# Another order of the small products in two PSUM banks, and X + Y on ScalarE

### Which function is being tuned?

```
y = layernorm(x)                      # row by row: x * rstd + nmr
xn = rms(y, w_norm_in)
probs = softmax(silu(mean(xn) @ w1) @ w2 + b2)          # p_medium, p_full
ssm = scan(state = lam * state + (1 - lam) * xn)
a1, a2 = softmax(q1 k1' * sc), softmax(q2 k2' * sc)     # q, k, v = xn @ w
slr = ((a1 - slr_lam * a2) @ v) @ wo
mixed = ssm + (p_medium + p_full) * slr
mixed[last row] += p_full * softmax(xn[last] @ landmarks' / sqrt(d)) @ landmarks
out = y + rms(concat(mixed, xn) @ mix_w, w_norm_out)
published = (mean(out) @ compress) @ publish            # softmax over one element is 1
x = x + (out + 0.1 * published @ expand)
```

### What does the change do?

- The six preparation steps become eight. Steps 2 to 5 hold only the projections. The router's second product is step 6, the landmark product step 7; the softmax of the router is finished on VectorE (dve_share) before the first combination of the next batch.
- In step 0 ScalarE copies psS once for each half (xnT), and psS counts as free after that. xnTh and the input of the scan are then made from xnT in SBUF.
- The bus: compress and publish write to psS, in tiles 6 and 7, and expand comes in tile 0 of the next batch. In tiles 4, 6 and 7 PE waits for the copy of psS before it.
- X + Y is made by ScalarE as X * (rstd + 1) + nmr, a tile at a time, in place in X, behind tiles 1 and 3; GpSimd makes rstd + 1 and no longer adds.

```diff
-    STEPS = 6
+    STEPS = 8
...
+            nc.gpsimd.tensor_scalar(rstd1[:, q, :], rstd[:, q, :], 1.0, None, ALU.add).then_inc(root1_done, 1)
...
-        def pool_xr(pool, b):
-            pool.wait_ge(y_done, 2 * b + 2)
-            nc.gpsimd.tensor_tensor(x_of(b), x_of(b), Y[:, :, :], ALU.add).then_inc(xr_done, 1)
+        def act_xr(act, b, h):
+            act.wait_ge(y_done, 2 * b + h + 1)
+            act.wait_ge(root1_done, b + 1)
+            for t in range(4 * h, 4 * h + 4):
+                i = nc.scalar.activation(X[:, b * TT + t, :], X[:, b * TT + t, :], ACT.Identity,
+                                         scale=rstd1[:, b % 2, t:t + 1], bias=nmr[:, b % 2, t:t + 1])
+            i.then_inc(xr_done, 1)
...
             if step == 0:
-                pe.wait_ge(xTh_done, 2 * b + 2)
+                pe.wait_ge(xT_done, 2 * b + 2)
...
+            elif step == 6:
+                pe.wait_ge(r2_shift, b + 1)
+            elif step == 7:
+                pe.wait_ge(r3_done, b + 1)
...
+            elif step == 6:
+                pe.wait_ge(r1_done, b + 1)
+                nc.tensor.matmul(psS[:, 1, 0:3], silb[:, :], A["w2"][:, :], start=True, stop=True)
+                nc.tensor.matmul(psS[0:NL, 1, 8:9], arow[:, :], A["ones"][0:1, 0:1], start=True, stop=True).then_inc(r2_ready, 1)
+            elif step == 7:
+                pe.wait_ge(r2_shift, b + 1)
+                nc.tensor.matmul(psS[:, 1, 16:17], A["lm"][:, :], acol[:, :], start=True, stop=True).then_inc(r3_ready, 1)
...
                 for h in (0, 1):
-                    if h == 1 and step == 2:
-                        pe.wait_ge(r2_shift, b + 1)
-                    elif h == 1 and step == 3:
-                        pe.wait_ge(r3_done, b + 1)
...
                     nc.scalar.activation(xnT[:, b % 3, half(h)], psS[:, h, :], ACT.Copy, scale=A["w_in"][:, 0:1],
                                          accum_out=rsum[:, h:h + 1]).then_inc(xT_done, 1)
-                    nc.scalar.activation(ema_in[:, half(h)], psS[:, h, :], ACT.Copy,
-                                         scale=A["woml"][:, 0:1]).then_inc(ema_scaled, 1)
-                    if h == 0 and b >= 1:
-                        act.wait_ge(proj_ready, 8 * b)
-                    nc.scalar.activation(xnTh[:, half(h)], psS[:, h, :], ACT.Copy,
-                                         scale=A["w_in"][:, 0:1]).then_inc(xTh_done, 1)
+                act.wait_ge(xT_done, 2 * b + 2)
+                if b >= 1:
+                    act.wait_ge(proj_ready, 8 * b)
+                for h in (0, 1):
+                    nc.scalar.activation(xnTh[:, half(h)], xnT[:, b % 3, half(h)], ACT.Copy).then_inc(xTh_done, 1)
...
+                nc.scalar.activation(ema_in[:, :], xnT[:, b % 3, :], ACT.Copy, scale=A["oml"][:, 0:1]).then_inc(ema_scaled, 2)
...
+        def bus_bank(k, tail):
+            return psS[:, 0, :] if k in (1, 2) and not tail else psM
...
-                    if not tail:
-                        pe.wait_ge(o_done, PR * (b + 1) + 2)
-                    i = nc.tensor.matmul(psM[:, 0:1], A["compress"][:, :], busc[:, 0:1], start=True, stop=True)
+                    i = nc.tensor.matmul(bus_bank(k, tail)[:, 0:1], A["compress"][:, :], busc[:, 0:1], start=True, stop=True)
...
-                if b >= 1 and t in (4, 5, 6, 7):
-                    pe_bus(pe, b - 1, t - 4)
+                if b >= 1 and t in (4, 6, 7):
+                    pe.wait_ge(pt_done, n + 1)
+                    pe_bus(pe, b - 1, (4, 6, 7).index(t))
+                if b >= 2 and t == 0:
+                    pe_bus(pe, b - 2, 3)
...
+                if b + 1 < BATCH and t in (1, 3):
+                    act_xr(act, b + 1, t // 2)
```

More of the change, by code:

```diff
@@ L1014, in attention_phase @@
         rstd, rmsin, nmr = sb("rstd", [P, 2, TT]), sb("rmsin", [P, 2, TT]), sb("nmr", [P, 2, TT])
+        rstd1 = sb("rstd1", [P, 2, TT])
         tmp = sb("tmp", [P, TT])
@@ L1068, in attention_phase @@
         mix_ready, oc_done, o_done, sq_done = sem("mix_ready"), sem("oc_done"), sem("o_done"), sem("sq_done")
-        xr_done = sem("xr_done")
+        xr_done, root1_done = sem("xr_done"), sem("root1_done")
         ms_done, rr_done, o2_done = sem("ms_done"), sem("rr_done"), sem("o2_done")
@@ L1146, in pool_roots @@
                 pool.wait_ge(xn_done, 2 * b - 2)
+                pool.wait_ge(xr_done, 2 * b - 2)
             link(nc.gpsimd.tensor_scalar(tmp[:, :], var, LN_EPS, None, ALU.add))
@@ L1160, in act_y @@
                     act.wait_ge(v_ready, b)
-                    act.wait_ge(xr_done, b)
             for t in range(4 * h, 4 * h + 4):
@@ L1212, in pe_step @@
                 if step == 2:
[L1213 to L1216, removed]
                     pe.wait_ge(xTl_done, 2 * b + 2)
-                elif step == 3:
-                    pe.wait_ge(r2_done, b + 1)
-                    nc.tensor.matmul(psS[:, 1, 16:17], A["lm"][:, :], acol[:, :], start=True, stop=True).then_inc(r3_ready, 1)
                 lo, hi = A["wpL"][:, w * P:w * P + P], A["wpH"][:, w * P:w * P + P]
                 for h in (0, 1):
-                    if h == 1 and step == 2:
-                        pe.wait_ge(r2_shift, b + 1)
-                    elif h == 1 and step == 3:
-                        pe.wait_ge(r3_done, b + 1)
                     nc.tensor.matmul(psS[:, h, :], hi, xnTh[:, half(h)], start=True, stop=False)
@@ L1236, in act_step @@
                         act.wait_ge(r1_ready, b)
-                        act.wait_ge(ema_done, b)
-                        if b >= 4:
-                            act.wait_ge(flogits_ready, min(M.EARLY, b - 3))
                         if b >= 3:
@@ L1243, in act_step @@
                                          accum_out=rsum[:, h:h + 1]).then_inc(xT_done, 1)
-                    nc.scalar.activation(ema_in[:, half(h)], psS[:, h, :], ACT.Copy,
-                                         scale=A["woml"][:, 0:1]).then_inc(ema_scaled, 1)
-                    if h == 0 and b >= 1:
-                        act.wait_ge(proj_ready, 8 * b)
-                    nc.scalar.activation(xnTh[:, half(h)], psS[:, h, :], ACT.Copy,
-                                         scale=A["w_in"][:, 0:1]).then_inc(xTh_done, 1)
+                act.wait_ge(xT_done, 2 * b + 2)
[3 more added lines that the diff above has]
+                    nc.scalar.activation(xnTh[:, half(h)], xnT[:, b % 3, half(h)], ACT.Copy).then_inc(xTh_done, 1)
+                if b >= 1:
+                    act.wait_ge(ema_done, b)
+                if b >= 4:
+                    act.wait_ge(flogits_ready, min(M.EARLY, b - 3))
+                nc.scalar.activation(ema_in[:, :], xnT[:, b % 3, :], ACT.Copy, scale=A["oml"][:, 0:1]).then_inc(ema_scaled, 2)
             elif step == 1:
@@ L1255, in act_step @@
                                      accum_out=arcn[:, 1:2]).then_inc(arc_exp, 1)
-            else:
+            elif step == 6:
+                act.wait_ge(r2_shift, b + 1)
+                nc.scalar.activation(p3[:, 0:3], p3[:, 0:3], ACT.Exp, accum_out=p3[:, 3:4]).then_inc(r2_exp, 1)
+            elif step < 6:
                 for h in (0, 1):
-                    if h == 1 and step == 2:
-                        act.wait_ge(r2_shift, b + 1)
-                        nc.scalar.activation(p3[:, 0:3], p3[:, 0:3], ACT.Exp, accum_out=p3[:, 3:4]).then_inc(r2_exp, 1)
                     k = 8 * b + 2 * (step - 2) + h
@@ L1309, in dve_step @@
                 nc.vector.tensor_copy(ysum[:, b % 3:b % 3 + 1], psS[:, 0, TT * DH:TT * DH + 1]).then_inc(v_done, 1)
-            elif step == 2:
+            elif step == 6:
                 n[0] += 5
@@ L1316, in dve_step, with dve_share, link @@
                 nc.vector.tensor_scalar(p3[:, 0:3], p3[:, 0:3], p3[:, 4:5], None, ALU.subtract).then_inc(r2_shift, 1)
[L1317 to L1322, removed]
-            else:
[L1324 to L1328, removed]
+            elif step == 7:
+                dve.wait_ge(r3_ready, b + 1)
+                dve.wait_ge(ema_done, b + 1)
+                dve.wait_ge(r2_done, b + 1)
+                nc.vector.scalar_tensor_tensor(out=ssmT[:, b % 3, SEQ - 1:SEQ], in0=psS[:, 1, 16:17], scalar=p3[:, 2:3],
+                                               in1=ssmT[:, b % 3, SEQ - 1:SEQ], op0=ALU.mult, op1=ALU.add).then_inc(r3_done, 1)
+            else:
                 for h in (0, 1):
                     dve_proj(dve, b, step - 2, h)
+        def dve_share(dve, b):
+            n = [9 * b + 7]
+            def link(ins):
+                n[0] = n[0] + 1
+                ins.then_inc(rchain, 1)
+                dve.wait_ge(rchain, n[0])
+            dve.wait_ge(r2_exp, b + 1)
+            link(nc.vector.reciprocal(p3[:, 5:6], p3[:, 3:4]))
+            link(nc.vector.tensor_scalar(p3[:, 0:3], p3[:, 0:3], p3[:, 5:6], None, ALU.mult))
+            nc.vector.tensor_tensor(pl[:, b % 2:b % 2 + 1], p3[:, 1:2], p3[:, 2:3], ALU.add).then_inc(r2_done, 1)
         def pe_s(pe, n):
@@ L1418, in pe_mix @@
```

(49 more changed lines are left out.)

### What does the profiler show before the change?

How to read it: one execution, slowest core, us unless ns; L and a number is a source line. 1 busy time by engine, 2 the same in 40 slices (tenths; PEclk the granted TensorE clock), 3 DMA queues, 4 the chain that set the end, 5 groups by cost and what they waited for, 6 DMA issues and landing times. The chain is left out here.

```text
span 1699.8 us, 22416 instructions
## 1 busy us (share of the span) xinstructions
PE 1342.6 (79%) x6296; PEld 1020.6 (60%) x6296; DVE 1169.1 (69%) x2981; ACT 933.9 (55%) x2000; POOL 754.0 (44%) x712
## 2 busy tenths in 40 slices
PE   2159999899991578888888887887489999999960
PEld 2147777677771455655666565655367777777750
DVE  7858887566662467777688888787367777566632
ACT  3226666576761457557565656554046666676740
POOL 1774777644444122222124444325106777444444
PEclk9999999999996569879787878788789999999985
DMA  9865666766742000000001000000066666766628
GB/s 303 297 214 192 214 207 218 260 219 210 249 155 68 25 25 20 6 26 1 26 1 38 13 13 14 15 12 26 6 243 202 213 220 223 255 232 216 229 71 282
DMA packets 80603, 232.05 MB, mean 137 GB/s; under 512 B 15648, under 2 KB 32864, under 8 KB 69472
## 3 DMA queue, kind: packets, MB, share of 16 engines
q1 hardware_dynamic: 62304, 193.10, 34.4%
q0 software_dynamic: 18176, 37.52, 6.1%
HBM read 171.51 MB, written 59.06 MB: 136 GB/s over the span
## 5 line engine op out<-in xcount | busy, mean ns | idle before, releaser
L620 POOL DMA_INDIRECT ytok<-ffn_ysb,ffn_rowid x312 | 318.5, 1021 | 343.4 <-ACT ffn_ysb L460 271.8
L565 DVE TENSOR_TENSOR ffn_hl<-ffn_h,ffn_hh 128x512 fp32r<-128x512 f32 x312 | 215.8, 692 | 165.8 <-ACT ffn_hh L446 162.5
L446 ACT ACTIVATE ffn_hh<-ffn_h 128x512 fp32r<-128x512 f32 x312 | 197.2, 632 | 230.8 <-DVE ffn_h L560 228.3
L560 DVE TENSOR_TENSOR ffn_h<-ffn_rg,ffn_psU 128x512 f32<-128x512 f32 x312 | 212.8, 682 | 67.8 <-PE ffn_psU L324 51.1
L614 POOL DMA_INDIRECT xsort<-ffn_xnd,r_sidx x192 | 198.7, 1035 | 92.4 <-issue 57.9
L439 ACT ACTIVATE ffn_rg<-ffn_psG 128x512 f32<-128x512 f32 x312 | 184.4, 591 | 62.9 <-PE ffn_psG L324 61.4
L1356 ACT ACTIVATE at_Ex<-at_psE,at_nmax 128x1024 f32<-128x1024 f32 x128 | 142.4, 1114 | 62.4 <-DVE at_nmax L1348 62.3
L1348 DVE TENSOR_REDUCE at_nmax<-at_psE 128x1 f32<-128x1024 f32 x128 | 150.3, 1216 | 4.2 <-PE at_psE L1342 4.2
L1393 ACT ACTIVATE at_PT<-at_psS 128x1024 f32<-128x1024 f32 x64 | 65.5, 1023 | 146.8 <-PE at_psS L1385 146.7
L394 PE MATMUL ffn_psY<-ffn_hh,ffn_W 128*128 128x512 f32 x312 | 129.7, 416 | 16.0 <-ACT ffn_yTs L452 15.7
L322 PE MATMUL ffn_psG<-ffn_xsh,ffn_W 128*128 128x512 f32 x312 | 139.8, 448 | 0.0
(11 more groups left out here) (278 smaller groups left out, 2815.1 us busy)
## 6 DMA issues: line engine op xcount, KB each, us to landing
ffn_W<-wsplit SPq DMA_DIRECT2D x78, 1024.0 KB, 5.2
ffn_W<-wsplit SPq DMA_DIRECT2D x78, 512.0 KB, 4.1
ffn_xs<-xsort SPq DMA_DIRECT2D x78, 260.0 KB, 3.8
wsplit<-ffn_W SPq DMA_DIRECT2D x8, 1536.0 KB, 7.5
at_yy<-ytok SPq DMA_DIRECT2D x16, 512.0 KB, 4.3
ffn_ysb<-ytok SPq DMA_DIRECT2D x16, 512.0 KB, 7.3
ffn_ysb<-in_weights SPq DMA_DIRECT2D x8, 768.0 KB, 8.1
ytok<-ffn_ysb,ffn_rowid POOLq DMA_INDIRECT x312, 4.1
```

The costliest lines, as they stand in the source:

```text
L446: nc.scalar.activation(hh[:, i % 2, f, :], h[:, n % 2, :], ACT.Copy).then_inc(hh_done, 1)
L560: nc.vector.tensor_tensor(h[:, n % 2, :], rg[:, n % 2, :], psU[:, n % 2, 0:BLK], ALU.mult).then_inc(hid_done, 1)
L565: nc.vector.tensor_tensor(hl[:, i % 2, f, :], h[:, n % 2, :], hh[:, i % 2, f, :].bitcast(F32), ALU.subtract).then_inc(hl_done, 1)
L620: pool.indirect_dma_start(ytok, bass.IndirectOffsetOnAxis(ap=rowid[:, i, c:c + 1], axis=0), ysb[:, i % YR, c, :], None).then_inc(sent[i % ...
```

### How long did it take before?

| | us |
|---|---|
| median of 3 runs | 1708.51 (1707.14 to 1711.86) |
| profiled execution, own time | 1701.55 |
| span of its trace | 1699.8 |
| PE busy | 1342.6 (79%) |
| VectorE (DVE) busy | 1169.1 (69%) |
| ScalarE (ACT) busy | 933.9 (55%) |
| GpSimd (POOL) busy | 754.0 (44%) |

### What was expected?

No engine was taken as full; PE waits on doubly used banks lengthen the attention phase's tile ring. 27 - 8 - 4 + 5 is 20 us, about 24 with the clock: predicted 1685 us, range 1662 to 1704.

### Faster or slower?

Change in run time: -0.52%.

| | before | after |
|---|---|---|
| median, us | 1708.15 (14 runs) | 1697.44 (14 runs) |
| ratio, 95% interval | | 0.9948 [0.9933, 0.9963] |
| profiled execution, own time, us | 1701.55 | 1697.26 |
| its granted clock | 0.888 | 0.886 |

The change is worth 10.7 us, 0.5%. I had forecast 1685 us, range 1662 to 1704. The direction was right and the size less than half of the forecast. The two profiled executions differ by 4.3 us only: the one of the kernel before is among the fastest of its 14 runs (1701.12 to 1712.64), so the traces show where time went and the medians how much.

The account below looks back on a forecast made before the run.

Parts of the forecast that it names:

- ScalarE frees psS after two passes: In step 0, two ScalarE passes, one a half, instead of six would remove 18.1 us of PE idle, longest 3.1.
- The landmark product leaves step 3: In projection step 3, moving out the product that split the two halves would remove 13.1 us of PE idle.
- steps 6 and 7 cost about 8: psS held for two more tiles, each with a VectorE chain before the next transposes: 0.5 us each, 8 in all.
- The bus no longer queues behind VectorE's addition: Small bus products stop waiting on psM for the VectorE addition that frees it, removing waits of 14.2 and 8.7 us.
- ScalarE's 31 us fit into its idle time: Its 64 new operations, 491 ns each, sit behind tiles 1 and 3; with 137.1 us idle before psS copies, charged 4.
- The 5 us that GpSimd's freed time was to give back: GpSimd loses eight additions of 2446 ns beside VectorE's work; VectorE and transfer order may gain 3 to 6 us.
- Half of 54.1 us credited: Of the PE waits removed in the attention phase, 27 us counted as time, since VectorE soon limits and some waits move.

### Why the forecast had the right direction and twice the size

What the change is made of, and what each part measured: a sum of one strong gain and of parts that cost. With the new step 0 alone (ScalarE frees the two banks after two passes instead of six) the kernel took 1685.17 us, ratio 0.9879 [0.9847, 0.9911]. With step 0 alone taken back out of the changed kernel it took 1710.76 us, ratio 1.001. With step 0 and the moved router products it took 1697.34 us, which is the time of the whole change, 1697.44. So the main cause of the outcome is the new step 0, worth 22.5 us (15 to 26 by its interval), of which the other parts, and the router's move first, take back 12. In the sum of the forecast step 0 stood with about 9 us and the other three parts together with a gain of about 11; measured, they cost 12 beside the new step 0 and nothing without it.

Point by point:

- ScalarE frees psS after two passes: right, and undersized. I had 18.1 us of waits there and credited half, 9 us; it gave 22.5. In the traces, which are 16.4 us apart, tile 0 of a batch shrank from 9.82 to 8.22 us, and PE's idle time a batch from 12.39 to 10.47. The first psS copy came 4.4 us sooner after step 0 of batch 0; 1.7 us of that is less idle time of PE, and the rest is work at a higher clock (0.72 against 0.59). A further 1.2 us a batch lies in tiles 5 and 6, of which tiles 2 and 7 take back 0.9, with less time at the lower clock (27.6 to 25.6 us a batch); what ties it to step 0 is not shown.
- The landmark product leaves step 3 (a wait of 13.1 us), and steps 6 and 7 cost about 8: this step failed. I took it as a small net cost, 1.5 us (half of 13.1 less 8). Added to step 0, the move cost 12.2 us. The wait of 13.1 us went away, and PE stood instead before the scores (15.6 us for the exponential, where there was 11.0) and before the transposes of the next tile (10.2 us for the K projection, where there was 0.6). PE's idle time did not fall (10.5 and 10.6 us a batch). Tile 4, where PE has no slack, fell into the lower clock: in batch 4 clock 0.82 instead of 1.00, 10.74 us instead of 8.74, for the same work.
- The bus no longer queues behind VectorE's addition (waits of 22.9 us, credited with half, 11.5): this step failed as well. That wait stood in front of the wait for the K projection, and VectorE makes both in one list, the addition first. With the bus moved PE waited 30.9 us for the K projection; with the bus put back in the changed kernel, 13.6 and 14.9 us one after the other, and the time was the same (1699.22 us). Two waits for one engine, one behind the other in its list, are one wait. Beside step 0 alone the bus' move even gave 1691.67 us, 6.5 more. In those two traces 4.4 of the 6.8 us between them stand ahead of the first tile, in the same code at a lower clock, so this price is not settled.
- ScalarE's 31 us fit into its idle time, at a charge of 4 us: right in size where it was measured beside step 0. There X + Y on ScalarE gave 1689.44 us, 4.3 us more, within what the intervals allow to be nothing. In the trace 3.1 us of it stand ahead of the first tile, where ScalarE makes batch 0. The 5 us that GpSimd's freed time was to give back did not show there. In the full change the same part was worth 6.4 us the other way (1703.86 us without it). Its sign stays open.
- Half of 54.1 us credited: the factor was laid evenly over waits that were worth from plus 22 to minus 12 us. The estimate of 24 us lies close to what step 0 alone gives; that is chance.

What stays open: why the prices do not add up. The router's products put back in the changed kernel restored tile 4 (10.08 to 8.90 us, clock 0.98) and yet the time stayed at 1699.05 us. In its trace 46.6 us pass from step 0 of batch 0 to the first psS copy, against 42.7 in the changed kernel and 39.1 with step 0 alone, at a granted clock of 0.50 throughout; whether its other executions do the same is not known. That the lower clock is how the router's move costs time is read from PE's rows. The nine kernels with the new step 0 agree: tile 4 took 8.86 to 8.93 us in the four that keep the router's products in steps 2 and 3, and 9.73 to 10.17 in the five that move them. With six passes in step 0 and the router's products moved it took 8.99, so the move alone does not lengthen it. No intervention on the clock alone showed it: one more wait at the old place left the clock in tile 4 at 0.82 in batches 3 and 4 and raised it in batch 5, and the time was 1699.65 us, the same.

The Trainium skill (TensorE: Matmul & The Clock Gate, Part 1) says that the clock has only two settings, full and half, set by how busy PE has lately been, and that the point of change is not tied to the start of the program. The trace agrees with the first and the last: the same 128x512 product takes 0.39 us at the one level and 0.63 at the other, and with step 0 alone three neighbouring products that take 0.51, 0.40 and 0.39 us at full clock took 0.51, 0.54 and 0.63: the change came in the middle of a run of work.

### What carries over to other kernels?

Before adding up waits that a change removes, ask of each what the engine would wait for next; if the same other engine makes that too, later in its list, the wait can be worth nothing, as the bus' wait was here. A bank that is freed earlier can be worth about all of the idle time that it shows, not half (22.5 us here, for waits of 18.1 in the loop and 2.7 before it). Where a stretch is filled by PE alone, look at the granted clock there, and not only at the waits: the same work took 8.74 or 10.74 us here. Time the parts of a bundled change one by one, since here one part alone was twice as good as the bundle. Add them one at a time as well as leaving them out: with the bus, the router or X + Y left out the time was 1699.22, 1699.05 and 1703.86 us, and none of these showed what the router's move costs.

### What did the runs show of the hardware?

The preparation of batch 0 is the same code in the kernel with step 0 alone and in the one with the bus moved as well, with the same waits of 1.46 us between the steps. It took 26.1 us in one trace and 30.6 in the other, from the first copy of step 0 to the first maximum. The two stretches (columns as in the earlier trace rows):

```profile
557.60:583.70 26.10, 18.66 (x75) 14.90 (x76) 13.27 (x31) 9.32 (x20) 3.39 (x4) 0.72 0.00 1
```

```profile
557.20:587.80 30.60, 23.22 (x75) 17.89 (x76) 13.45 (x32) 9.30 (x20) 3.32 (x4) 0.50 0.00 1
```

PE was idle for 7.4 us in both, so the whole difference is work at a lower clock. Step 3 in the first trace, then in the second (PE's timeline):

```profile
573.59 0.50 PE L1227 MATMUL at_psS<-at_xnTh,a_wpH 128*128 128x512 f32 x1
573.93 0.40 PE L1228 MATMUL at_psS<-at_xnTh,a_wpL 128*128 128x512 f32 x1
...
576.71 0.51 PE L1227 MATMUL at_psS<-at_xnTh,a_wpH 128*128 128x512 f32 x1 [1.46 <-DVE a_K L1271]
```

```profile
573.34 0.80 PE L1228 MATMUL at_psS<-at_xnTh,a_wpH 128*128 128x512 f32 x1
573.93 0.63 PE L1229 MATMUL at_psS<-at_xnTh,a_wpL 128*128 128x512 f32 x1
...
577.73 0.80 PE L1228 MATMUL at_psS<-at_xnTh,a_wpH 128*128 128x512 f32 x1 [1.46 <-DVE a_K L1272]
```

The mean granted clock of these stretches was 0.72 and 0.50: in the second PE never left 1.2 GHz. So one trace against another can differ by 4.5 us in 30 without any difference in the code of the stretch, and the medians of several runs have to decide on changes of this size.

In tile 1 of a batch (mean of batches 1 to 6) PE is busy for 13.3 of 14.35 us in the kernel with step 0 alone, and yet the granted clock is 0.61 there and 0.57 to 0.63 in every kernel here. In batch 4 the work includes the 128x32 products for V (3.62 us) and the row sums with one column (3.55 us). What keeps the clock down there was not tested.
